# A two-layer graph network: node products end eight decay groups sooner, sixteen gathers move into the front, and the pass's head loads in another order

**Trace summary.** One profiled execution on the slowest core, in us unless ns is written; L12 is line 12 of the kernel. 1 busy time (PEld: TensorE's weight loads), 2 busy tenths in 40 slices (PEclk: granted clock), 3 DMA queues, 4 the chain that ended last, 5 costly groups with the idle time before them and its releaser, 6 DMA issues. The chain is left out here.

```text
span 2892.6 us, 51954 instructions
## 1 busy us (share of the span) xinstructions
PE 2340.6 (81%) x12186; PEld 1777.8 (61%) x12186; DVE 2359.7 (82%) x5937; ACT 1601.5 (55%) x5264; POOL 1773.9 (61%) x1861
## 2 busy tenths in 40 slices
PE   4885999999999999999779947777777777777756
PEld 1342777777777777777535536666666666666655
DVE  7654899999999999999778847777777788777868
ACT  2552555555555555555547665555656566655547
POOL 2003777777777777777320047777777777777645
PEclk9876999999999999999689979888989999888869
DMA  6677777767777777776201143444343433343241
GB/s 120 135 235 215 209 204 202 205 202 207 205 203 205 204 207 205 203 205 195 75 10 35 35 90 86 86 87 87 86 87 86 87 86 83 76 87 86 63 68 45
DMA packets 252890, 383.11 MB, mean 132 GB/s; under 512 B 70470, under 2 KB 169328, under 8 KB 248882
## 3 DMA queue, kind: packets, MB, share of 16 engines
q0 software_dynamic: 84736, 236.04, 31.3%
q1 hardware_dynamic: 124994, 99.12, 12.9%
q10 hardware_dynamic: 42864, 44.64, 6.7%
HBM read 339.13 MB, written 40.46 MB: 131 GB/s over the span
## 5 line engine op out<-in xcount | busy, mean ns | idle before, releaser
L1937 POOL DMA_INDIRECT pair<-d_table,pair x831 | 791.6, 953 | 461.2 <-issue 248.7
L1132 POOL DMA_INDIRECT pair<-d_table,index x884 | 841.6, 952 | 276.4 <-issue 257.4
L1363 PE MATMUL e_p_x<-big,e_oht 128*128 x1768 | 454.7, 380 | 0.0
L2167 PE MATMUL e_p_r<-pair,e_oh 128*122 128x132 f32 x1768 | 295.9, 315 | 118.1 <-ACT pair L2092 84.6
L1363 PEld LDWEIGHTS e_p_x<-big,e_oht 128*128 128x128 f32 x1768 | 336.8, 190 | 46.1
L2072 ACT COPY pair<-pair 128x132 f32 x884 | 199.8, 297 | 295.8 <-SPq L1924 176.2
L2141 PE MATMUL e_p_x<-pair,iden 128*128 128x264 f32 x884 | 313.9, 441 | 46.0 <-ACT pair L2072 31.0
L1309 ACT COPY e_bound<-e_p_r 122x272 f32<-122x272 f32 x442 | 164.4, 384 | 325.5 <-PE e_p_r L1387 297.0
L1996 DVE TENSOR_TENSOR big<-big,pair 120x132 f32 x884 | 210.0, 291 | 162.8 <-ACT pair L2092 141.0
L2167 PEld LDWEIGHTS e_p_r<-pair,e_oh 128*122 128x122 f32 x1768 | 248.2, 209 | 151.0 <-issue 71.5
L2143 PEld LDWEIGHTS e_p_x<-big,e_oht 128*128 128x128 f32 x1768 | 305.7, 215 | 40.8
(11 more groups left out here) (401 smaller groups left out, 4323.4 us busy)
## 6 DMA issues: line engine op xcount, KB each, us to landing
e_node<-d_node ACTq DMA_DIRECT2D x28, 960.0 KB
e_node<-d_node SPq DMA_DIRECT2D x111, 240.0 KB
d_table<-pair SPq DMA_DIRECT2D x54, 360.0 KB, 4.1
pair<-d_table,index POOLq DMA_INDIRECT x884
pair<-d_table,pair POOLq DMA_INDIRECT x831
e_feat<-in_edge_attr ACTq DMA_DIRECT2D x442, 16.0 KB
e_feat<-in_edge_attr SPq DMA_DIRECT2D x442, 16.0 KB
e_gate<-d_gate SPq DMA_DIRECT2D x56, 64.5 KB
```

Of the source, the lines that this page charges most:

```text
L1132: nc.gpsimd.indirect_dma_start(rows[:, c % RQ0 * QS + t, 0:3 * D], None, k.d_table0, bass.IndirectOffsetOnAxis(ap=k.index0[:, c * QS + t:c ...
L1363: last = M(x[:, t, :], oht[c % 3][:, t * P:(t + 1) * P], qm[:, bass.ds(of[t], 1), :], start=False, stop=True, skip_group_check=True)
L1937: nc.gpsimd.indirect_dma_start(tiles[:, q % RT * QS + t, :], None, k.d_table1, bass.IndirectOffsetOnAxis(ap=index1[:, q * QS + t:q * QS + ...
L2167: last = M(p_r[h][0:R_LAST + 1, t - 2 * h, 0:W], oh[w % 2][:, t, :], rows[:, w % RQ * QS + t, :], start=True, stop=True)
```

**Old kernel.**

- median of 3 runs: 2894.39 us
- profiled execution, its own time: 2894.41 us
- its span in the trace: 2892.6 us
- mean granted TensorE clock: 0.915
- DVE busy: 2359.7 us (82%)
- PE busy: 2340.6 us (81%)
- GpSimd busy: 1773.9 us (61%)
- GpSimd, gathers of the first pass (L1132): 884, 841.6 us
- front ends, first pass starts: about 260.7 us
- first pass, DVE reaches quad 0: 286.0 us

**Task.**

```python
# layer 0, tables (the "front")
Q = x @ Wq;  K = x @ Wk;  V = x @ Wv                    # one product per 120-node block
m = proj(expmap(x, c), c)                               # node position, a scale times x
decay = exp(decay_scale * tanh(relu([edge_time, et] @ Wd1 + bd1) @ Wd2 + bd2))   # per edge, 8 heads
# layer 0, edges (the "pass"), per edge (src, dst)
q = Q[dst] + rel_q[type]
k = K[src] + rel_k[type] + (edge_attr @ Wt + bt);  v = V[src] + rel_v[type]
euclid = sum(q * k, per head) / sqrt(16) * decay
dist = norm(m[src] - m[dst])
logits = alpha * euclid - (1 - alpha) * beta * dist * decay
out[dst] = softmax-weighted sum of v over the edges of dst
```

**Change tried.** The 54 product blocks are spread over 22 slots, groups 24 to 45, instead of 30. GpSimd, before its decay gather of step chunk 5, waits for all table stores and then issues the gathers of the first four quads of the pass; the pass's own gather loop begins at quad 4. In the pass's head SyncE issues the first node load and the features of quads 0 to 2, then the first group of gates and decays, then the second node load and the features of quads 3 and 4, and then the link loads, which used to come right behind the first group.

```diff
+HEAD0 = 4
 def tables0(nc, k, ctx):
-    FROM, MORE = 24, 2
+    FROM, UNTIL, MORE = 24, 46, 1
     def blocks(j):
-        slots = NGR + MORE - FROM
-        return range((j - FROM) * NBP // slots, (j - FROM + 1) * NBP // slots) if j >= FROM else ()
+        slots = UNTIL - FROM
+        return range((j - FROM) * NBP // slots, (j - FROM + 1) * NBP // slots) if FROM <= j < UNTIL else ()
-    def on_gpsimd(pl):
+    def on_gpsimd(pl, edge_major):
         pl.wait_ge(toact, 1)
         for c in range(C):
+            if c == UNTIL // (P // TG):
+                pl.wait_ge(edge_major, 4)
+                for u in range(KT):
+                    pl.wait_ge(row_out[u], 16 * ((NBP + KT - 1 - u) // KT))
+                first_gathers(nc, k, pl)
+def gather_quad0(nc, k, pl, rows, c):
+    for t in range(QS):
+        nc.gpsimd.indirect_dma_start(
+            rows[:, c % RQ0 * QS + t, 0:3 * D], None, k.d_table0,
+            bass.IndirectOffsetOnAxis(ap=k.index0[:, c * QS + t:c * QS + t + 1], axis=0))\
+            .then_inc(k.gathered[c % RQ0], 16)
+def first_gathers(nc, k, pl):
+    rows = Carve(k.pair)([P, RQ0 * QS, R0])
+    apart(pl, k.passed)
+    for c in range(HEAD0):
+        gather_quad0(nc, k, pl, rows, c)
 def edges0(nc, k):
                     sp.dma_start(wbd[t * TE_ROWS:(t + 1) * TE_ROWS, t, :], io["L0_gnn_Wt"]).then_inc(weights_in, 16)
+                load_node(None, 0)
+                for c in range(3):
+                    load_feat(None, c)
                 load_group(None, 0)
+                load_node(None, NQN)
+                for c in range(3, 5):
+                    load_feat(None, c)
                 link_loads(nc, k, sp, LQ0 * QS)
...
-                for c in range(0, 4, NQN):
-                    load_node(None, c)
-                for c in range(5):
-                    load_feat(None, c)
                 whole(emit)
...
-                for c in range(sz.quads):
+                for c in range(HEAD0, sz.quads):
                     gather(None, c)
```

More of the change, by code:

```diff
@@ L655, in blocks @@
     def blocks(j):
-        slots = NGR + MORE - FROM
-        return range((j - FROM) * NBP // slots, (j - FROM + 1) * NBP // slots) if j >= FROM else ()
+        slots = UNTIL - FROM
+        return range((j - FROM) * NBP // slots, (j - FROM + 1) * NBP // slots) if FROM <= j < UNTIL else ()
     def group_of(b):
-        return next(j for j in range(FROM, NGR + MORE) if b in blocks(j))
+        return next(j for j in range(FROM, UNTIL) if b in blocks(j))
     def loads(J):
@@ L959, in _ @@
                 er["gpsimd"](pl)
-                tab["gpsimd"](pl)
+                tab["gpsimd"](pl, er["edge_major"])
             @block.vector
```

**After the run.** Run time went up by 0.59%.

The changed kernel takes 2913.86 us (median of 8 runs, 2905.13 to 2920.11), the kernel before 2894.12 us in the runs beside it: ratio 1.0059, 95% interval [1.0036, 1.0083]. By that ratio it is about 17 us slower (the medians lie 19.7 us apart). The profiled execution took 2913.95 us with a span of 2912.1 us, 19.5 us more than the one before.

What follows compares the result with a forecast made beforehand. The prediction took DVE as the bound, with the gathers just keeping up. From 2894.4 us it took 2 for the front, added 6 for quad 0 and took some 2 for less starving: 2896 us, range 2876 to 2903.

Steps and rivals of the forecast that it cites:

- no change the likeliest: Whole kernel: time within 0.3% of before, chance 0.60, against 0.28 for faster and 0.12 for slower.
- DVE paces the pass, so the gathers' head start buys nothing: Edge pass: DVE, busy 95.16 of 100 us, sets the pace, so the gathers' 20 us head start gains nothing.
- The strongest rival: Edge pass: GpSimd's 884 gathers set the pace; sixteen fewer save up to 20 us, about 2878 us; faster had chance 0.28.
- quad 0 comes 6 us later after the start of the pass: Head of the pass: link loads about 8 us later, node wait of 1.88 us gone, quad 0 about 6 us later.
- the front: that it ends 2 us earlier: Last groups of the front: the last decay store no longer waits for product copies, so the front ends about 2 us earlier.
- the sixteen gathers roughly fit beside the last six decay groups: End of the front: sixteen gathers take GpSimd about 20 us beside the last six decay groups, and roughly fit.
- The credit of 2 us for "a little less starving": In the sum for the kernel's time: some 2 us taken off for a little less starving.

**Why the prediction was wrong.**

The prediction said 2896 us, range 2876 to 2903, with no change the likeliest; the kernel measured 2913.86 us, ratio 1.0059 [1.0036, 1.0083], slower.

**The main cause.** Two parts of the change add up. The reordered loads at the head of the edge pass put the link loads, which DVE needs before anything else, behind five quads of features: DVE reaches quad 0 31.70 us after the start of the pass instead of 25.33. That reordering alone measured 1.0024 [0.9996, 1.0051]; with only the link loads put back in front it measured 0.9985 [0.9967, 1.0002]. And the sixteen gathers in the front (the stage ahead of the pass, which makes the decay values in 52 groups and the product blocks beside them) cost 7 to 8 us, 95% interval 3.6 to 10.5: with products and gathers moved and the loads in their old order the kernel measured 1.0036, with the products moved alone 1.0006, medians 2911.65 and 2903.59 us on one chip. The three parts, 0.0006, 0.0030 and 0.0024, make 0.0060, and the whole change measured 0.0059; with intervals of 0.002 and more on each, that they meet so closely is luck.

**The step "DVE paces the pass, so the gathers' head start buys nothing" held.** From quad 0 to quad 220 DVE took 1095.5 us before and 1097.0 us after, though GpSimd was four quads ahead; GpSimd gave the lead back in a single wait of 25.7 us for PE to free a slot of the ring that the gathers fill (19.2 us with the loads of the head as before). The strongest rival, that GpSimd's unbroken row of gathers paces the pass, fell with that. An engine that never pauses (81 gathers in 100 us, before and after) need not be the one that sets the pace.

**The step "quad 0 comes 6 us later after the start of the pass" held.** The sum was eight microseconds of issue ahead of the link loads less 1.88 us of a wait that goes; the trace shows 8.7 us of issue and 6.37 us in all.

**The step that failed is the front: that it ends 2 us earlier, and that the sixteen gathers roughly fit beside the last six decay groups and so cost nothing.** In the timed runs the front's two parts together cost 0.0036, some 10 us, instead of giving 2. Three things were wrong in it:

- The gathers were weighed by GpSimd's own time alone, and what has to follow them was put at nothing. They need every table row in DRAM, and the last table store landed at 244.1 us, 5 us after group 45, the last with products, was done (239.15). From there it was 17.8 us to the store of the last decay group (261.85). The gathers, 1.25 us from one to the next, held GpSimd for 19.7 us, until 263.8. With some 2.5 us for that store to land, by the kernel with the products moved alone, the sixteen themselves fit, with no slack.
- GpSimd works in order. The next-to-last gather of decay rows, which went at 249.95 us with the products moved alone, had to stand behind them, so two such gathers and two stores of 512 KB ended the front together: 12.4 us from the last group to the pass instead of 10.0. With eight gathers instead of sixteen it was 10.4 us.
- The products' move itself gains at the end: from the last group to the pass it takes 10.0 us instead of 17.6, and the six groups that have lost their products take 21.8 us, against 25.2, 33.2 and 32.7 us in three executions with the products in them. It loses ahead of that, where the same products stand closer: group 45 is done at 235.0 us, against 217.9, 228.0 and 215.8 us. Alone it measured 1.0006 [0.9988, 1.0025]: no gain was seen, where 2 us were forecast.

**The credit of 2 us for "a little less starving" in the pass was nowhere.** From quad 0 to quad 220 the pass took 1.5 us longer; this term rested on no row.

**The range** left 7 us above the estimate, which was too little for the front: its two parts missed their forecast by 12 us, and it was the less certain of the two steps.

**What stays open:** of the gathers' 7 to 8 us the marks of the traces show 4.3, of which 2.4 lie between the last decay group and the pass. That lies within the interval, so there may be no rest. Their traffic did not slow the last decay groups, which took 14.8 us from group 46 to group 51 with the gathers beside them and without (one profile each); a version with the same gathers but little traffic wasn't tried.

**What to carry to other kernels.**

Before work is moved ahead of a barrier, ask which engine paces what lies behind it; here the lead of an engine that didn't pace came back as a wait in the ring. When loads at the head of a stage are put in another order, follow the engine that paces the stage back to its first need: here the place of four tiny loads (56x32 numbers, 7 KB, and less) decided 9 us. And work pushed onto an in-order queue must be compared with the next thing on that queue that others wait for, from the moment it can start, not from the moment the engine is idle.

**What the runs showed of the hardware.**

The front of one and the same program ended at very different times: pass start at 260.70, 264.80 and 278.91 us in three executions of kernels whose fronts don't differ, and the kernel before spread from 2886.38 to 2914.32 us in 31 runs. In the one that came last, PE was granted 0.51 between 220 and 260 us (0.71 in the profile before) and was busy 37.71 of 40 us instead of 24.97; its front was still running, while in the kernel before the last decay group was done at 243.1 us. Same columns as before; first the kernel before, then the one with the new head alone:

```profile
220.00:260.00 40.00, 24.97 (x171) 14.44 (x170) 17.37 (x58) 13.39 (x37) 1.88 (x2) 0.71 0.71 221
```

```profile
220.00:260.00 40.00, 37.71 (x190) 19.70 (x188) 14.96 (x50) 15.39 (x40) 0.94 (x1) 0.51 0.59 166
```

A step of a few microseconds can't be read from such a stretch between two single profiles.

That the clock has just two levels is also what the Trainium skill says ("TensorE: Matmul & The Clock Gate", Part 1: The HAM clock gate), with K either 4 or 8 of 8 pulses; the stretches here agree where they lie within one level (0.50 or 1.00) and show means where they span a change. The same section says that the number of matmuls that run at the low clock before it rises differs from run to run of one kernel; in the same 40 us the three fronts above had granted clocks of 0.71, 0.59 and 0.51.

A busy PE did not bring the clock back up for a while: in a kernel in which PE repeated a product in each of the last groups, the clock fell from 1.00 after a wait of PE of 1.20 us, and then PE was busy 4.00 of every 4.00 us from 246 to 262 us, at 0.61 and then 0.50. It was at 1.00 again from 264 us on.
